# Other units for the side steps of three attentions with heads of 8

**Profile.** One profiled execution on the slowest core, in us unless ns is written; L12 is line 12 of the kernel. 1 busy time (PEld: TensorE's weight loads), 2 busy tenths in 40 slices (PEclk: granted clock), 3 DMA queues, 4 the chain that ended last, 5 costly groups with the idle time before them and its releaser, 6 DMA issues. The chain is left out here.

```text
span 6150.5 us, 94705 instructions
## 1 busy us (share of the span) xinstructions
PE 4965.6 (81%) x30212; PEld 2570.7 (42%) x30212; DVE 3680.5 (60%) x7374; ACT 3311.7 (54%) x5224; POOL 1463.1 (24%) x1452
## 2 busy tenths in 40 slices
PE   6888858659989858847888748699999999999657
PEld 2222458624444438832222435333334334334435
DVE  4333454477777775337777772376666666765662
ACT  5888614425555523427888512466665666665212
POOL 1110125424334314522322138100000000000147
PEclk8999869869999968979999768899999999999678
DMA  3222221213333321132222303200000000000213
GB/s 78 62 58 52 51 43 39 64 48 90 91 88 95 94 45 39 39 83 48 63 47 63 79 15 55 49 1 0 0 0 0 0 0 0 0 0 0 64 27 49
DMA packets 227987, 264.41 MB, mean 43 GB/s; under 512 B 36842, under 2 KB 194378, under 8 KB 221320
## 3 DMA queue, kind: packets, MB, share of 16 engines
q1 hardware_dynamic: 184276, 194.33, 12.0%
q0 software_dynamic: 43392, 66.05, 6.0%
HBM read 163.33 MB, written 96.12 MB: 42 GB/s over the span
## 5 line engine op out<-in xcount | busy, mean ns | idle before, releaser
L3885 ACT ACTIVATE prob_wide<-slot_wide 128x1024 f32<-128x1024 f32 x512 | 494.0, 1016 | 149.7 <-PE slot_wide L3784 149.7
L2169 ACT ACTIVATE prob_decay<-slot_decay 128x640 f32<-128x640 f32 x512 | 359.1, 706 | 342.4 <-PE slot_decay L2016 341.2
L996 ACT ACTIVATE prob_relative<-slot_relative 128x1024 f32<-128x1024 f32 x512 | 501.1, 1064 | 65.0 <-PE slot_relative L839 63.5
L2503 DVE TENSOR_TENSOR slot_decay<-slot_decay,dtab_decay 128x512 f32<-128x512 f32 (+3 forms) x1024 | 453.9, 493 | 129.4 <-PE slot_decay L1995 102.6
L996 ACT ACTIVATE prob_rms<-slot_rms 128x1024 f32<-128x1024 f32 x512 | 493.2, 1056 | 45.2 <-PE slot_rms L839 42.9
L3784 PE MATMUL slot_wide<-qT_wide,kT_wide 64*128 64x512 f32 x2048 | 508.8, 615 | 2.9 <-ACT prob_wide L3885 2.9
L1358 DVE TENSOR_TENSOR prob_relative<-prob_relative,rtab_relative 128x1024 f32<-128x1024 f32 (+1 forms) x256 | 401.1, 1572 | 183.2 <-ACT prob_relative L996 176.0
L3797 PE MATMUL obank_wide<-prob_wide,v_wide 128*64 128x512 f32 x2048 | 467.7, 598 | 1.8 <-DVE zT_wide L3947 1.8
L3250 POOL TENSOR_TENSOR xn_choice_b<-X,stats_choice_b 128x512 f32<-128x512 f32 x8 | 8.4, 1045 | 1893.0 <-DVEq L3432 1893.0
L3933 DVE TENSOR_TENSOR sums_wide<-sums_wide,prob_wide 128x1024 f32<-128x1024 f32 x256 | 313.6, 1225 | 30.6 <-DVE zT_wide L3947 3.6
L3753 PE MATMUL bench_wide<-wT_wide,xnT_wide 128*128 128x512 f32 x512 | 264.6, 638 | 44.5 <-ACT sq_wide L3843 24.9
(11 more groups left out here) (843 smaller groups left out, 10712.7 us busy)
## 6 DMA issues: line engine op xcount, KB each, us to landing
scratch_decay<-parts_decay SPq DMA_DIRECT2D x192, 128.0 KB, 2.4
qst_decay<-scratch_decay SPq DMA_DIRECT2D x128, 128.0 KB
scratch_rms<-parts_rms SPq DMA_DIRECT2D x96, 128.0 KB, 2.4
kst_rms<-scratch_rms POOLq DMA_DIRECT2D x96, 128.0 KB, 5.6
kst_decay<-scratch_decay SPq DMA_DIRECT2D x192, 64.0 KB
kin_decay<-scratch_decay SPq DMA_DIRECT2D x192, 64.0 KB
scratch_relative<-parts_relative SPq DMA_DIRECT2D x96, 128.0 KB, 2.4
kst_relative<-scratch_relative POOLq DMA_DIRECT2D x96, 128.0 KB, 6.1
```

Source lines behind the costliest of these rows:

```text
L996: nc.scalar.activation(prob[:, Q % 2, p:G:2, at:at + m], slot[:, u % 3].rearrange("p (k c) -> p k c", k=2)[:, :, 0:m], ACT.Exp).then_inc(e ...
L2169: nc.scalar.activation(prob[:, Q % 2, j, 0:c1 - c0], slot[:, u % 3, c0:c1], ACT.Exp).then_inc(exp_done, 1)
L2503: last = nc.vector.tensor_tensor(sl, sl, dtab[:, h, 0:m], ALU.mult)
L3885: nc.scalar.activation(prob[:, Q % 2, u % 4, :], slot[:, u % 2, :], ACT.Exp).then_inc(exp_done, 1)
```

**Old kernel.**

| what | value |
|---|---|
| time, median of 3 runs | 6166.21 us |
| lowest and highest | 6165.61 and 6178.63 us |
| the profiled execution's own time | 6152.33 us |
| its span | 6150.5 us |
| PE (TensorE matmul) busy | 4965.6 us, 81% |
| DVE (VectorE) busy | 3680.5 us, 60% |
| ACT (ScalarE) busy | 3311.7 us, 54% |
| POOL (GpSimd) busy | 1463.1 us, 24% |
| mean granted TensorE clock | 0.899 |

**Task.**

```python
# rms
qkv = x @ Wqkv.T + bqkv
q, k, v = jnp.split(qkv, 3, axis=-1)
q = _rmsnorm(q, wq)
k = _rmsnorm(k, wk)
attn = jax.nn.softmax(jnp.einsum('bqhd,bkhd->bhqk', qf, kf), axis=-1)
z = jnp.einsum('bhqk,bkhd->bqhd', attn, vf)
return z @ Wo.T + bo
# decay
bias = incidence * weights[None] * bias_scale[None, :, None, None]
logits = std_logits + bias
attn = jax.nn.softmax(jnp.where(causal_mask[None, None], -jnp.inf, logits), axis=-1)
# relative
scores = scores + compute_bias(rel_emb, S, S)
```

**Patch.** The plans of the three attentions get other unit numbers, and in the function for rms and relative the step TURN_X leaves the steps that stand a unit earlier in ScalarE's program. Only the order in each engine's program changes; the instructions are the same.

```diff
@@ narrow_attention (rms and relative)
         PLANS = {
-            "rms": dict(qkv=(3, 4, 6, 7), norm=(8, 9, 11, 12), lnexp=10, o3=9, z=14, y=23, turn=(13, 15),
-                        mid=1, o=(19, 25, 30), lag=2, lead=1),
-            "relative": dict(qkv=(3, 5, 7, 9), size=11, turn=(11, 14), mid=1, o3=17, z=19, y=23, peak=22, bound=27,
-                             o=(21, 25, 30), lag=2, lead=1),
+            "rms": dict(qkv=(3, 4, 7, 9), norm=(10, 11, 14, 15), lnexp=13, o3=11, z=12, y=15, turn=(17, 19),
+                        mid=1, o=(20, 27, 31), lag=2, lead=1),
+            "relative": dict(qkv=(4, 5, 8, 10), size=11, turn=(13, 16), mid=1, o3=12, z=18, y=20, peak=22, bound=28,
+                             o=(21, 26, 29), lag=2, lead=1),
...
-        ACT_STEPS = ("TURN_X", "LINE", "QKV", "TURN_QK", "TURN_Z")
+        ACT_STEPS = ("LINE", "QKV", "TURN_QK", "TURN_Z")
@@ decay_attention
-            "decay": dict(line=(3, 4), qkv=(6, 7, 8, 9), cross=5, norms=9, root=(13, 15), lnexp=14, ext=16, size=17,
-                          turn=(12, 14, 19, 21), mid=1, o3=10, z=16, y=23, peak=22, bound=24, o=(18, 25, 30), lag=2,
+            "decay": dict(line=(3, 4), qkv=(7, 8, 11, 12), cross=5, norms=9, root=(13, 16), lnexp=15, ext=17, size=18,
+                          turn=(15, 16, 19, 20), mid=1, o3=10, z=14, y=18, peak=23, bound=27, o=(20, 24, 31), lag=2,
                           lead=0),
```

**Forecast.** All three stages were taken to run close to TensorE or ScalarE, with only idle time to win. Rms -8, relative -11 and decay +1 us took 6166 to 6148 us, range 6095 to 6194.

**Effect.** The edit cost 0.69% of the run time.

The changed kernel takes 6201.43 us (median of 10 runs, 6192.09 to 6231.35) against 6165.91 us before (median of 10, 6146.29 to 6178.63). The ratio is 1.0069, with a 95% interval of 1.0051 to 1.0087: it is slower by 0.7%, some 40 us (35.5 us between the medians, 42.5 us by the ratio).

What follows compares the result with a forecast made beforehand.

Steps and rivals of the forecast that it cites:

- way to end slower: Rms and decay: late gather stops both engines 3.2 us in each of 15 batches, decay's first stack 1 us late; 6190 to 6205 us.
- the late gather: Rms: second turning moves from unit 15 to 19, 4.7 us later; 1.5 us spare is used up, unit 0 waits about 3.2 us.
- the norm wait "goes": Rms: TensorE's 2.82 us wait at the first turning for VectorE's normalised q and k mostly goes, about 2.8 us a batch.
- ScalarE feels only a part of unit 0's wait: Rms: ScalarE, some two units behind, feels a part of unit 0's 3.2 us wait; rms taken as 0.5 us a batch better.
- Decay, 0.1 us a batch lost: Decay: stacks start about 3.4 us later, near their limit; 0.1 us a batch lost, +1 us.
- Relative, 0.7 us a batch won: Relative: TensorE idles 87 us in about 11 batches, 2 units later is harmless; 0.7 us a batch won, -11 us.
- the meeting of P*V and a side step: All three stages: winnable is engine idle time where a 1 us P*V and a side step meet in one unit.
- The landing time: Rms: the last gather takes 5.6 us from issue to landing, which left 1.5 us to spare before unit 0.

**Why the prediction was wrong.**

The forecast was 6148 us, a gain of 18; the change costs about 40. The measured outcome is the sum of three plans: the rms stage (from its first exponential to its last) became 36.1 us longer, decay 43.9 us longer, relative 32.8 us shorter. The main cause of the loss is that side steps (the products, turnings and output steps between the score steps) came too close to what they wait for. In decay these are neighbours on the one PSUM bank that they share: three such steps put close together on the kernel before lengthened the stage by 24.5 us. In rms it is the same, and in addition the gather of the next batch's keys, which starts at the second turning and now ends after unit 0 wants it: with the keys gathered early and two output steps moved away, the changed rms stage fell by 61.1 us. About 20 of decay's 43.9 us are not tied to a cause by any run; up to 9 of them can be TensorE's clock, 0.97 against 0.99.

The prediction's own way to end slower, 6190 to 6205 us, holds the measured 6201, but partly by luck. It put the loss on the late gather in rms (3.2 us in each of 15 batches) and on a stack in decay that is 1 us late. Decay's loss came from the shared bank instead and was larger than that of rms, and a gain in relative made up for part of it.

- **Rms, the late gather: right as a mechanism, and the wait was sized about right.** The prediction said that moving the second turning from unit 15 to 19 would use up 1.5 us of slack and leave unit 0 waiting some 3.2 us a batch. Measured: 38.4 us over 15 batches, 2.6 us each, where the kernel before did not wait in the steady state. With the keys gathered early, from a held copy of the first batch's keys, the rms stage fell from 691.2 to 675.7 us. With the close output steps moved apart but the keys still late it stayed long (699.0 us), and the wait for the keys grew to 59.6 us. With both it fell to 630.1 us, 25.0 us below before, of which up to 15.3 us can be the clock (0.98 against 0.95). So in the changed kernel the late gather acts as a floor under the batch: what the steps in front of it save is waited at unit 0. One other place for those steps was tried.
- **Rms, the norm wait "goes", 2.8 us a batch won: this step failed.** The wait for the normalised q and k did go (39.4 us). But it was replaced by 26.5 us at the first TURN_O (the turning of an output group), put in the unit right behind the second turning of q and k, and 21.7 us at TURN_Z (the turning of the finished z), one unit behind the TURN_O whose z it needs. The prediction named this as a way to lose, gave it no place in the sum, and took the net for a gain of 8 us; rms lost 36.1.
- **Rms, ScalarE feels only a part of unit 0's wait, being two units behind.** This does not seem to hold. ScalarE's waits for score slots rose from 22.9 us to 70.4 us over the stage; with the keys early they were 33.9 us, a fall of 36.5 us where TensorE had waited 38.4 us for the keys. In that run ScalarE waited 24.2 us in another place, for the turned x, so the two numbers do not pair off exactly.
- **Decay, 0.1 us a batch lost: this step failed, by most.** The prediction looked there only at the path to the stacks. That path was no cost in the changed kernel: TensorE waited 0.6 us in all for a landing of the stacked rows that the first scores need. What cost was the bank. TensorE's waits on the shared bank for a drain (VectorE's bf16 parts and its update of X) rose from 21.5 us to 73.0 us over the stage (29.7 + 23.8 + 19.5), beside a stage 43.9 us longer. Moving the output product Y from 23 to 18, the first TURN_O from 18 to 20 and the last turning from 21 to 20, on the kernel before, lengthened the stage by 24.5 us; putting four such steps back on the changed kernel shortened it by 19.6. The 24 us by which that second kernel's stage is still longer than before are not settled one by one; its trace has 39.1 us at two remaining close pairs and 11.9 us for late stacks.
- **Relative, 0.7 us a batch won: the right side, a third of the size.** The plan of relative alone made the kernel 0.77% faster (interval 0.51 to 1.03%) and its stage 36.9 us shorter, 2.3 us a batch. The prediction counted on TensorE's collisions, and TensorE's waits for a drain of the shared bank did fall, from 58.1 to 37.9 us. ScalarE's copy of the P*V bank, which the prediction did not look at, waited 69.6 us before and 20.8 us after. Its own unit did not move; that it is reached sooner with fewer side steps beside P*V is what the rows suggest. How much of the gain belongs to which no run took apart.
- **Free of P*V is not free.** The plans put most of TensorE's side steps into units without P*V, and the argument took the meeting of P*V and a side step as what there was to win. With 10 or more steps on one bank in 32 units, that rule pushes them together: such units are only half of all. In decay Y at 18 shares its unit with P*V besides.

The landing time bore the sum: 5.6 us before, 5.5 us after, for a gather of 128 KB on GpSimd's queue, six of them issued within 3.3 us. For the last of the six, on which the sum was built, single landings read 6.4 us before and 6.0 after, so its slack was nearer 0.7 us than 1.5. Nor is the time a constant: the same six gathers, moved away from the stores and from the gather of q, landed in 3.5 us. The Trainium skill ("DMA: Bandwidth & Descriptors", section "Anatomy of one DMA — SWDGE (gpsimd) path") fits one such transfer as 2.0 us plus its bytes at 436 GB/s, an estimate of 2.3 us here. The trace does not agree, with 5.5 us and, moved away, 3.5 us, and the measurement decides: with 2.3 us the prediction would have seen 4.8 us of slack and no wait at unit 0.

**What to carry to other kernels.**

When steps share one buffer, look first at the distance between them, counted to the end of the drain; in decay it decided more than what else stood in their unit. Write down for each step the engine that frees the bank and how long it takes, and leave that much before the next. Before a step is moved later, follow what it starts to the place that waits for it: in rms the slack was at most about one unit (1.5 us), and the move took four. And where two costs are in a row, removing one can uncover the other or only move the wait, so a pair has to be tried together as well as singly.

**What the runs showed that was not expected.**

Two costs in rms did not add up. With the keys gathered early the changed stage fell by 15.5 us, with two output steps moved apart it grew by 7.8 us, and with both it fell by 61.1 us (691.2 to 630.1), of which 11.9 us are TensorE's busy time at a clock of 0.98 against 0.96. The first uncovered a wait of 25.1 us for the normalised x that had lain under the wait for the keys; the second only fed the wait for the keys.

The time behind the wide attention differs by 29 us between the two profiles (425.1 and 454.1 us from its last exponential to the end) in the same code. It goes with TensorE's clock: the same 1701 matmuls were busy 269.04 us at a granted clock of 0.73 before and 301.25 us at 0.68 after. Over all eight profiles the stretch takes 424.5 to 430.3 us in four and 449.1 to 454.5 us in four, and the kernel with the relative plan alone, the fastest of all, has 454.5. A difference of that size in one profile's span says nothing about this change, while the relative stage was 664.9 us with the changed kernel and 660.8 to 665.8 us in the other runs with its new plan.
